# Cross attention on eight cores: another order of the steps in three engines' queues

## The chip, the cores and the metric

The kernel runs on one Trainium2 chip, the same program on 8 cores, each on its own 2 of the 16 batch elements; the cores exchange nothing. The metric is the device time of one execution, in microseconds, of the slowest core. Profiles are of one execution, and of the slowest of its cores (core 2 here).

## What is computed

Two transformer layers, each an attention and a mixture of experts, all with residual sums, in float32:

```python
x = x + _L0_xattn_ref(_layernorm(x), ctx, ctx, gamma)
x = x + _L0_ffn_ref(_layernorm(x), ...)
x = x + _L1_xattn_ref(_layernorm(x), ctx, ...)
x = x + _L1_ffn_ref(_layernorm(x), ...)
```

The change lies in the third line. For 128 tokens of 256 channels per batch element and 8 groups of heads of 128 channels it computes

```python
q, qx = ln(fp8_linear(ln_out, wq)), ln(fp8_linear(ln_out, wqx))     # two heads of each in a group
k, v = ln(fp8_linear(ln_out, wk)), fp8_linear(ln_out, wv)           # one head of each in a group
kx, vx = ln(cond @ w_k), cond @ w_v                                 # from the context
cat = concat(softmax(q k^T / sqrt(128)) v, softmax(qx kx^T / sqrt(128)) vx)
out = fp8(cat / proj_smooth) @ wproj * (proj_in_scale * proj_w_scale)
```

where `fp8` clips to 448, rounds to bfloat16 and then to float8 e4m3.

## The kernel before, in words

Each engine has one program, and its instructions run in the order in which they are written; between engines there are counting semaphores only. The stages follow one another: attention a (steps by head), experts b, cross attention c with tag `"c"` (the function `attention` with `cross` true), causal attention d (the same function, other branches), experts e. The weights come through a ring of 16 slots. GpSimd issues a load of each chunk to the upper part (`Weights.load`, L196), ScalarE writes the negative of its bfloat16 part to the lower part (`Weights.negate`, L210), and GpSimd issues a second load that adds the chunk onto it (`Weights.lower`, L219), so that upper and lower together hold the weight to twice the precision. The tables `LOADS`, `LOWERS` and `NEGATES` say in which step which chunk has its turn. In stage c the negations of steps 0 to 10 are of 1280 columns, those of steps 11 to 15 of 1536, 1024, 1536, 1024 and 1536.

Stage c has 16 steps u: 8 groups of heads by 2 batch elements. A step is a chain that passes through all engines:

- TensorE `project_q`, `project_kv` (L1323, 24 products); ScalarE `evac_q` (L1419, bank of q to `qs`), `evac_kv` (L1426)
- VectorE `statistics(0)` of the four q heads (L1489, waits for `q_out` of `evac_q`), `statistics(1)`, `aggregate` (L1499), `variance` (L1507)
- GpSimd `root`: variance to the power of -0.5 (L1256, `ca_rstd`)
- VectorE `normed` (L1515, `ca_nq`), TensorE `turn_qk` (L1336, 6 transposes), ScalarE `evac_qk` (L1446, four instructions)
- TensorE `scores` (L1347), VectorE `minimum` (L1540, `ca_nmax`), ScalarE `exps` (L1435, four exponentials with their sums), VectorE `reciprocal` (L1547), GpSimd `scale` (L1237, `ca_prob`)
- TensorE `turn_prob` (L1356), ScalarE `evac_prob` (L1459, `ca_probT`), TensorE `weighted` (L1367, probabilities by values)
- VectorE `smoothed` (L1554) and five rounding steps (L1002 to L1006, the last writes `ca_cat`); TensorE `out_proj` (L1382, 8 products into the accumulating bank F)

The helper `ticks` writes the programs as a software pipeline: in tick t it calls each entry (lag, f) of `stages` in the order of the list for step t - lag, if there is such a step. After tick 15 the steps that are left are called in the order of the list `tail`, whose entries (f, n) mean f of step 15 - n. Each engine has its own lists. So ScalarE does in tick t: `evac_q`(t), `evac_kv`(t), `negate`(t), `evac_qk`(t-1), `exps`(t-2), `evac_prob`(t-3). VectorE's tick is: `normed`(t-1), `reciprocal`(t-3), and then `smoothed`(t-5) and the rounding steps of t-5, laid between `statistics`(t), `aggregate`(t), `variance`(t) and `minimum`(t-2). GpSimd's list, which is not changed, is `scale`(t-3), the planned lower and load, `root`(t). After the tail VectorE waits for the last `out_proj` and adds bank F to x (L1592); stage d begins with a norm of it.

Buffers that couple the steps: one bank each for scores, transposed probabilities, weighted sums O and F, so that for example `scores`(u) waits for `exps`(u-1), and `weighted`(u) for `smoothed`(u-1); two slots for `qs`, `prob`, `probT`, `nq`, `qk`, `cat`; five for `kv`.

Of the kernel before, what the change touches and what calls it, by code (L numbers as in the profile page):

```python
# [1164 lines left out]
def attention(k: Kernel, w: Weights, form, t, scope, target, heads=None):  # L1165
# [109 lines left out]
    def _(pe):  # L1275
# [111 lines left out]
                mm.then_inc(f_ok, 1)  # L1387
        project_q, project_kv = project(0), project(1)
        if cross:
            stages = [(0, project_q), (0, project_kv), (1, turn_qk), (2, scores), (3, turn_prob), (4, weighted),  # L1390
                      (6, out_proj)]
            tail = [(scores, 1), (turn_qk, 0), (out_proj, 5), (weighted, 3), (turn_prob, 2), (scores, 0),
                    (turn_prob, 1), (weighted, 2), (out_proj, 4), (out_proj, 3), (weighted, 1), (turn_prob, 0),
                    (out_proj, 2), (weighted, 0), (out_proj, 1), (out_proj, 0)]
        else:
            tail = [(project_q, 0), (project_kv, 0), (turn_qk, 1), (scores, 1), (turn_prob, 2), (turn_qk, 0),
                    (out_proj, 3), (weighted, 2), (scores, 0), (turn_prob, 1), (out_proj, 2), (weighted, 1),
                    (turn_prob, 0), (out_proj, 1), (weighted, 0), (out_proj, 0)]
            stages = [(0, project_q), (0, project_kv), (1, turn_qk), (2, turn_prob), (3, out_proj), (1, scores),
                      (2, weighted)]  # L1400
# [3 lines left out]
    def _(act):  # L1404
# [62 lines left out]
                act.wait_ge(*summed(u - 2))  # L1467
            act.activation(cat[:, u % 2, 0].rearrange("p h q -> p (h q)"), O, ACT.Copy).then_inc(cat_hi, 1)
        if cross:
            stages = [(0, evac_q), (0, evac_kv), (0, negate), (1, evac_qk), (2, exps), (3, evac_prob)]  # L1470
            tail = [(exps, 1), (evac_qk, 0), (evac_prob, 2), (evac_prob, 1), (exps, 0), (evac_prob, 0)]
        else:
            tail = [(concat, 3), (value, 0), (evac_qk, 1), (negate, 0), (evac_prob, 2), (evac_qk, 0), (exps, 1),
                    (concat, 2), (evac_prob, 1), (exps, 0), (concat, 1), (evac_prob, 0), (concat, 0)]
            stages = [(3, concat), (0, value), (1, evac_qk), (2, evac_prob), (0, negate), (1, exps)]
# [3 lines left out]
    def _(dve):  # L1479
# [92 lines left out]

        if cross:
            rounding_steps = [smoothed] + [rounds(i) for i in range(len(ROUND_FP8))]
            stages = [(1, normed), (3, reciprocal), (5, rounding_steps[0]), (0, statistics(0)), (5, rounding_steps[1]),
                      (0, statistics(1)), (5, rounding_steps[2]), (0, aggregate), (5, rounding_steps[3]),
                      (0, variance), (2, minimum), (5, rounding_steps[4]), (5, rounding_steps[5])]
            rounded = lambda n: [(f, n) for f in rounding_steps]
            tail = [(normed, 0), (reciprocal, 2), (minimum, 1), *rounded(4), (reciprocal, 1), *rounded(3)[:4],
                    (minimum, 0), *rounded(3)[4:], *rounded(2)[:4], (reciprocal, 0), *rounded(2)[4:], *rounded(1),  # L1580
                    *rounded(0)]
        else:
            scaled, rotary_q, rotary_k = scale(dve), rotary(0), rotary(1)
            stages = [(2, reciprocal), (2, scaled), (3, second_part), (0, rotary_q), (0, rotary_k), (1, minimum)]
            tail = [(rotary_q, 0), (rotary_k, 0), (reciprocal, 2), (scaled, 2), (second_part, 3), (minimum, 1),
                    (reciprocal, 1), (scaled, 1), (second_part, 2), (minimum, 0), (reciprocal, 0),
                    (scaled, 0), (second_part, 1), (second_part, 0)]
# [102 lines left out]
```

## Time and profile before

| what | us |
|---|---|
| median of 3 runs | 416.36 (399.71, 416.36, 424.25) |
| the profiled execution | 402.19 |
| its span on the slowest core, first to last instruction | 400.4 |
| spans of the 8 cores | 396.0 to 400.4 |
| PE busy in the span | 356.9 (89%) |
| VectorE busy | 282.9 (71%) |
| ScalarE busy | 250.3 (63%) |
| GpSimd busy | 169.5 (42%) |

Times in the rows below are microseconds from the span's start. In a timeline a row is: start, duration, engine, line, operation, output<-inputs, shape, count, and in brackets the idle time before it with the instruction that ended it. Consecutive instructions of one kind are merged into one row. PE is TensorE, DVE is VectorE, ACT is ScalarE, POOL is GpSimd. Instructions of one engine overlap a little, so that the time from one start to the next is often shorter than a duration.

### The profile page before, as it was taken

What the parts mean: (1) busy time and instruction counts of PE and PEld (TensorE: products, weight loads), DVE (VectorE), ACT (ScalarE), POOL (GpSimd) and SP (SyncE); (2) the same over time, 40 slices, a digit from 0 to 9 for tenths busy, and PEclk for the clock granted to TensorE, in tenths of its full rate; (3) what the DMA queues carried; (4) which work ended last, traced back from release to release, by engine and by line L of the source; (5) the groups of instructions that cost most, each with busy time, mean ns of one, the idle gap of its engine ahead of it and who ended that gap; (6) DMA issues with size and microseconds to landing.
All of it is one profiled execution on the core that took longest, in us unless ns stands there. A gap on an engine that the chain in (4) does not pass through costs nothing.

```text
span 400.4 us, 7884 instructions; the slowest of 8 cores (396.0 to 400.4 us)
## 1 busy us (share of the span) xinstructions
PE 356.9 (89%) x2696; PEld 279.6 (70%) x2696; DVE 282.9 (71%) x862; ACT 250.3 (63%) x586; POOL 169.5 (42%) x230
## 2 busy tenths in 40 slices
PE   6899989999998758889999987876889879999996
PEld 3665558888884347778888876444666647888885
DVE  3699668899996666799999999563645546354444
ACT  2665537465556868999999984065867736654331
POOL 3878922232413244765665645264345431310000
PEclk8999989999999887999999999899899998999999
DMA  4999999999996889588586671829999957899000
GB/s 89 124 144 147 144 151 139 153 153 153 151 152 90 124 119 144 72 124 111 74 119 102 94 107 16 128 26 136 152 150 145 134 77 106 116 155 124 2 0 29
DMA packets 20952, 44.81 MB, mean 112 GB/s; under 512 B 4384, under 2 KB 5424, under 8 KB 20912
## 3 DMA queue, kind: packets, MB, share of 16 engines
q0 software_dynamic: 17280, 43.00, 76.6%
q1 hardware_dynamic: 3488, 1.05, 1.5%
q8 instruction: 22, 0.36, 0.4%
q10 hardware_dynamic: 144, 0.26, 0.2%
q14 instruction: 18, 0.15, 0.1%
HBM read 87.03 MB, written 0.26 MB: 218 GB/s over the span
## 4 chain that ended last, share of the span: by engine, by line
PE 33%; issue 21%; DVE 19%; POOL 17%; DMA 5%; ACT 3%; SPq 1%; POOLq 0%; DVEq 0%; ACTq 0%
PE ps L646 14%; PE ps L683 5%; POOL ca_rstd L1256 5%; POOL w_upper L196 4%; DVE ca_nq L1515 4%; POOL w_lower L219 4%; DMA w_upper<-in_e_w 3%; DVE ca_stats L1489 3%; PE ps L1323 2%; DVE ca_y L1554 2%; POOL a_prob L314 2%; PE ps L1382 2%; PE ps L452 2%; PE ps L430 2%; PE ps L1347 1%
## 5 line engine op out<-in xcount | busy, mean ns | idle before, releaser
L646 PE MATMUL ps<-m_XT,w_upper 128*128 128x256 bf16 x512 | 88.3, 278 | 0.2 <-DVE m_XT L737 0.2
L210 ACT ACTIVATE w_lower<-w_upper 128x1536 bf16<-128x1536 bf16 (+2 forms) x52 | 70.1, 1352 | 8.7 <-DMA w_upper<-in_e_w 8.7
L646 PE MATMUL ps<-m_XT,w_lower 128*128 128x256 bf16 x256 | 71.1, 278 | 0.0
L646 PEld LDWEIGHTS ps<-m_XT,w_upper 128*128 128x128 bf16 x512 | 50.9, 100 | 7.8 <-DVE m_XT L737 1.0
L683 PE MATMUL ps<-w_upper,m_hT 128*128 128x256 bf16 x256 | 43.6, 273 | 0.8 <-DVE x L832 0.6
L1323 PE MATMUL ps<-w_upper,ct_xs 128*128 128x256 bf16 (+1 forms) x256 | 36.5, 258 | 3.1 <-DVE ct_xs L1103 2.8
L683 PE MATMUL ps<-w_lower,m_hT 128*128 128x256 bf16 x128 | 34.9, 273 | 0.0
L606 ACT ACTIVATE m_hT<-m_hid 128x512 bf16<-128x512 f32 x32 | 20.0, 626 | 23.7 <-DVE m_hid L798 16.7
L1237 POOL TENSOR_TENSOR ca_prob<-ca_prob,ca_rsum 128x512 f32<-128x512 f32 x16 | 16.8, 1049 | 33.6 <-DVE ca_rsum L1547 33.6
L811 DVE TENSOR_TENSOR m_hT<-m_hid,m_hT 128x512 bf16<-128x512 f32 x32 | 22.0, 687 | 12.7 <-ACT m_hT L606 12.7
L219 POOL DMA_DIRECT2D w_lower<-in_e_w x16 | 14.2, 889 | 38.4 <-ACT w_lower L210 35.4
L1323 PE MATMUL ps<-w_lower,ct_xs 128*128 128x256 bf16 (+1 forms) x128 | 30.0, 258 | 0.0
L1446 ACT ACTIVATE ca_qk<-ps,cs_hw 128x256 f32<-128x256 f32 (+1 forms) x64 | 27.8, 538 | 3.0 <-PE ps L1336 3.0
L1323 PEld LDWEIGHTS ps<-w_upper,ct_xs 128*128 128x128 bf16 x256 | 23.9, 102 | 6.9 <-DVE ct_xs L1103 2.1
L683 PEld LDWEIGHTS ps<-w_upper,m_hT 128*128 128x128 bf16 x256 | 24.9, 98 | 4.6 <-DVE m_hT L811 1.6
L646 PEld LDWEIGHTS ps<-m_XT,w_lower 128*128 128x128 bf16 x256 | 25.5, 100 | 3.5
L219 POOL DMA_DIRECT2D w_lower<-in_b_w x16 | 14.2, 890 | 29.6 <-ACT w_lower L210 28.5
L806 DVE TENSOR_TENSOR m_hid<-ps,m_sig 128x512 f32<-128x512 f32 x16 | 11.1, 691 | 22.2 <-ACT m_sig L598 22.2
L1256 POOL TENSOR_TENSOR ca_rstd<-ca_var,half 128x6 f32<-128x6 f32 x16 | 22.0, 1377 | 10.7 <-DVE ca_var L1507 10.7
L1435 ACT ACTIVATE ca_prob<-ps,ca_nmax 128x128 f32<-128x128 f32 x64 | 22.8, 379 | 5.7 <-DVE ca_nmax L1540 5.7
L1264 POOL TENSOR_TENSOR da_nq<-da_ra,da_rb 128x512 f32<-128x512 f32 (+1 forms) x16 | 14.5, 968 | 23.2 <-DVE da_rb L1531 23.2
L598 ACT ACTIVATE m_sig<-ps 128x512 f32<-128x512 f32 x16 | 9.5, 596 | 23.4 <-PE ps L646 23.1
(230 smaller groups left out, 952.2 us busy)
## 6 DMA issues: line engine op xcount, KB each, us to landing
w_upper<-in_b_w POOLq DMA_DIRECT2D x16, 384.0 KB, 11.1
w_lower<-in_b_w POOLq DMA_DIRECT2D x16, 384.0 KB, 11.1
w_upper<-in_e_w POOLq DMA_DIRECT2D x16, 384.0 KB, 11.0
w_lower<-in_e_w POOLq DMA_DIRECT2D x16, 384.0 KB, 11.8
w_upper<-in_c_w POOLq DMA_DIRECT2D x16, 320.0 KB, 8.5
w_lower<-in_c_w POOLq DMA_DIRECT2D x16, 320.0 KB, 7.2
w_upper<-in_d_w POOLq DMA_DIRECT2D x4, 384.0 KB, 8.1
w_lower<-in_d_w POOLq DMA_DIRECT2D x4, 384.0 KB, 7.8
```

The lines of the kernel that those rows point to most:

```text
L196: pool.dma_start(self.parts[0][:, s, cols], self.chunks[n]).then_inc(self.upper_in[r], 16)
L210: act.activation(self.parts[1][:, s, cols], self.parts[0][:, s, cols], ACT.Copy, scale=-1.0).then_inc(self.negated, 1)
L219: pool.dma_start(self.parts[1][:, s, cols], self.chunks[n], accum_op=ALU.add).then_inc(self.lower_in[r], 16)
L606: act.activation(hT[:, s, 0].rearrange("p f t -> p (f t)"), hid[:, s, :], ACT.Copy).then_inc(h_hi, 1)
L646: mm = pe.matmul(GU[:, 2 * (u % 2) + half, blocks(f)], w.part(a, FIRST + u, at, at + P), XT[:, b, ch, :], start=(ch == 0 and (a, b) == PRO ...
L683: mm = pe.matmul(OUT[:, e % 2 * B + t, 0:D], hT[:, u % 2, b, f, t * P:(t + 1) * P], w.part(a, FIRST + u, at, at + D), start=(part == 0 and ...
L811: dve.tensor_tensor(hT[:, s, 1].rearrange("p f t -> p (f t)"), hid[:, s, :], hT[:, s, 0].rearrange("p f t -> p (f t)"), ALU.subtract).then ...
L1237: eng.tensor_tensor(prob[:, p], prob[:, p], rsum[:, p, :, None].to_broadcast([P, 4, P]), ALU.mult).then_inc(p_ok, 1)
L1256: pool.tensor_tensor(rstd[:, p, :], var[:, p, :], k.half[:, 0:NH], ALU.pow).then_inc(rstd_ok, 1)
L1323: mm = pe.matmul(QKV[:, bank, lo * P:hi * P], tokens(which, xpart, ch, b), weights, start=(ch == 0 and (wpart, xpart) == PRODUCTS[0]), sto ...
L1435: ins = act.activation(prob[:, p, h, :], S[:, h * P:(h + 1) * P], ACT.Exp, bias=nmax[:, p, h:h + 1], scale=-1.0, accum_out=sums[:, p, h:h ...
L1446: ins = act.activation(qk[:, p, a:b, :].rearrange("p h d -> p (h d)"), TQ[:, a // 4, a % 4 * P:(a % 4 + b - a) * P], ACT.Identity, bias=hw ...
```

## The change

On TensorE `out_proj` comes five ticks behind instead of six and stands ahead of `weighted`, which comes three ticks behind instead of four, in the tick of its own transposes, and ends the tick. On ScalarE `evac_prob` goes ahead of `exps`, and `negate` to the end of the tick. On VectorE the roundings come four ticks behind instead of five, in the same places. The tails are written anew to match. No instruction is added or taken away.

```diff
         if cross:
-            stages = [(0, project_q), (0, project_kv), (1, turn_qk), (2, scores), (3, turn_prob), (4, weighted),
-                      (6, out_proj)]
-            tail = [(scores, 1), (turn_qk, 0), (out_proj, 5), (weighted, 3), (turn_prob, 2), (scores, 0),
-                    (turn_prob, 1), (weighted, 2), (out_proj, 4), (out_proj, 3), (weighted, 1), (turn_prob, 0),
-                    (out_proj, 2), (weighted, 0), (out_proj, 1), (out_proj, 0)]
+            stages = [(0, project_q), (0, project_kv), (1, turn_qk), (2, scores), (3, turn_prob), (5, out_proj),
+                      (3, weighted)]
+            tail = [(scores, 1), (turn_qk, 0), (turn_prob, 2), (out_proj, 4), (weighted, 2), (scores, 0),
+                    (turn_prob, 1), (out_proj, 3), (weighted, 1), (turn_prob, 0), (out_proj, 2), (weighted, 0),
+                    (out_proj, 1), (out_proj, 0)]
...
         if cross:
-            stages = [(0, evac_q), (0, evac_kv), (0, negate), (1, evac_qk), (2, exps), (3, evac_prob)]
-            tail = [(exps, 1), (evac_qk, 0), (evac_prob, 2), (evac_prob, 1), (exps, 0), (evac_prob, 0)]
+            stages = [(0, evac_q), (0, evac_kv), (1, evac_qk), (3, evac_prob), (2, exps), (0, negate)]
+            tail = [(exps, 1), (evac_qk, 0), (evac_prob, 2), (exps, 0), (evac_prob, 1), (evac_prob, 0)]
...
             rounding_steps = [smoothed] + [rounds(i) for i in range(len(ROUND_FP8))]
-            stages = [(1, normed), (3, reciprocal), (5, rounding_steps[0]), (0, statistics(0)), (5, rounding_steps[1]),
-                      (0, statistics(1)), (5, rounding_steps[2]), (0, aggregate), (5, rounding_steps[3]),
-                      (0, variance), (2, minimum), (5, rounding_steps[4]), (5, rounding_steps[5])]
+            stages = [(1, normed), (3, reciprocal), (4, rounding_steps[0]), (0, statistics(0)), (4, rounding_steps[1]),
+                      (0, statistics(1)), (4, rounding_steps[2]), (0, aggregate), (4, rounding_steps[3]),
+                      (0, variance), (2, minimum), (4, rounding_steps[4]), (4, rounding_steps[5])]
             rounded = lambda n: [(f, n) for f in rounding_steps]
-            tail = [(normed, 0), (reciprocal, 2), (minimum, 1), *rounded(4), (reciprocal, 1), *rounded(3)[:4],
-                    (minimum, 0), *rounded(3)[4:], *rounded(2)[:4], (reciprocal, 0), *rounded(2)[4:], *rounded(1),
-                    *rounded(0)]
+            tail = [(normed, 0), (reciprocal, 2), (minimum, 1), *rounded(3)[:4], (reciprocal, 1), *rounded(3)[4:],
+                    (minimum, 0), *rounded(2)[:4], (reciprocal, 0), *rounded(2)[4:], *rounded(1), *rounded(0)]
```

## Rows read from the trace of the kernel before

**Rows 1.** Stretch, its length; PE, PEld, DVE, ACT, POOL busy (instructions); PEclk; DMA share; GB/s.

```profile
171.93:231.89 59.96, 58.37 (x535) 52.52 (x534) 58.76 (x271) 55.87 (x161) 36.75 (x39) 1.00 0.73 105
```

**Rows 2.** The chain that ended last: one step of it (start, us, what).

```profile
192.32 1.36 POOL ca_rstd L1256
193.71 0.04 DVE ca_nq L1515
```

**Rows 3.** Timeline of DVE: one step, and statistics of steps 5 and 15.

```profile
171.93 0.86 DVE L1489 BATCH_NORM_STATS2 ca_stats<-ca_qs 128x6 f32<-128x128 f32 x4
...
189.91 0.86 DVE L1489 BATCH_NORM_STATS2 ca_stats<-ca_qs 128x6 f32<-128x128 f32 x4
...
192.14 0.68 DVE L1540 TENSOR_REDUCE ca_nmax<-ps 128x4 f32<-128x512 f32 x1
...
231.89 0.86 DVE L1489 BATCH_NORM_STATS2 ca_stats<-ca_qs 128x6 f32<-128x128 f32 x4
```

**Rows 4.** Timeline of ACT: one step.

```profile
189.64 1.26 ACT L210 ACTIVATE w_lower<-w_upper 128x1280 bf16<-128x1280 bf16 x1
190.80 1.71 ACT L1446 ACTIVATE ca_qk<-ps,cs_hw 128x256 f32<-128x256 f32 x4
192.85 0.37 ACT L1435 ACTIVATE ca_prob<-ps,ca_nmax 128x128 f32<-128x128 f32 x1 [0.35 <-DVE ca_nmax L1540]
...
194.24 0.61 ACT L1459 ACTIVATE ca_probT<-ps 128x512 f32<-128x512 f32 x1
194.71 0.62 ACT L1419 ACTIVATE ca_qs<-ps 128x512 f32<-128x512 f32 x1
```

**Rows 5.** Groups by line and shape, ACT, 171.93 to 231.89: busy, mean ns | idle.

```profile
L210 ACT ACTIVATE w_lower<-w_upper 128x1536 bf16<-128x1536 bf16 x3 | 4.4, 1475 | 0.0
```

**Rows 6.** Timeline of PE: one step.

```profile
189.38 0.87 PE L1336 MATMUL ps<-ident,ca_nq 128*128 128x128 f32 x6
...
190.99 0.60 PE L1356 MATMUL ps<-ident,ca_prob 128*128 128x128 f32 x4
191.42 0.60 PE L1367 MATMUL ps<-ca_probT,ca_kv 128*128 128x256 f32 x2
...
192.29 0.27 PE L1382 MATMUL ps<-w_upper,ca_cat 128*128 128x256 bf16 x1
...
193.16 0.38 PE L1323 MATMUL ps<-w_upper,ct_xs 128*128 128x256 bf16 x2
```

**Rows 7.** Timelines of PE, ACT and DVE in ticks 2 and 3.

```profile
153.67 1.27 PE L1336 MATMUL ps<-ident,ca_nq 128*128 128x128 f32 x6
...
155.35 1.71 ACT L1446 ACTIVATE ca_qk<-ps,cs_hw 128x256 f32<-128x256 f32 x4
...
159.76 0.60 ACT L1419 ACTIVATE ca_qs<-ps 128x512 f32<-128x512 f32 x1
...
160.40 0.87 DVE L1489 BATCH_NORM_STATS2 ca_stats<-ca_qs 128x6 f32<-128x128 f32 x4 [0.31 <-ACT ca_qs L1419]
...
162.32 0.68 DVE L1540 TENSOR_REDUCE ca_nmax<-ps 128x4 f32<-128x512 f32 x1
```

**Rows 8.** Timelines of ACT, PE and DVE behind tick 15, the stage's tail.

```profile
241.34 0.63 ACT L1459 ACTIVATE ca_probT<-ps 128x512 f32<-128x512 f32 x1
...
241.54 1.16 PE L1347 MATMUL ps<-ca_qk 128*128 128x128 f32 x8 [0.92 <-ACT ca_qk L1446]
...
242.77 0.68 DVE L1540 TENSOR_REDUCE ca_nmax<-ps 128x4 f32<-128x512 f32 x1
...
245.94 0.17 DVE L1547 RECIPROCAL ca_rsum<-ca_sums 128x4 f32<-128x4 f32 x1
...
254.80 0.75 DVE L1592 SCALAR_TENSOR_TENSOR x<-ps,cs_proj,x 128x512 f32<-128x512 f32 x1 [1.66 <-PE ps L1382]
```

**Rows 9.** Timeline of PE: the six transposes behind two waits of different length.

```profile
148.50 1.54 PE L1336 MATMUL ps<-ident,ca_nq 128*128 128x128 f32 x6 [3.02 <-DVE ca_nq L1515]
...
165.74 0.87 PE L1336 MATMUL ps<-ident,ca_nq 128*128 128x128 f32 x6 [1.83 <-DVE ca_nq L1515]
```

## The prediction

> **What bounds the kernel now.** I read the stages by stretch first, then the chain that ended last, then the timeline of each engine for one step, and last the two ends of stage c. The change touches stage c alone. From the statistics of step 5 (171.93) to those of step 15 (231.89) [rows 3] there are ten equal steps in 59.96 us: 6.00 a step. In that stretch VectorE is busy for 58.76 and TensorE for 58.37 of 59.96, at the full TensorE clock (1.00), ScalarE for 55.87 [rows 1]. The chain shows what sets the 6.00: GpSimd's power ends at 193.68, and `normed` begins at 193.71 [rows 2]. VectorE has then just done what stands between `variance` and `normed`. So a step is VectorE's own sum, with the power closing the same gap. The change removes no VectorE instruction and leaves the power where it is between variance and `normed`. A gain per step is therefore excluded; what can be gained lies in the two ends of the stage, and what can be lost lies in a wait that VectorE does not have now.
>
> In what follows a step counts from its statistics: s = 189.91 for the step shown [rows 3].
>
> **ScalarE's negation.** Before, the time from `minimum` to the next statistics goes like this. `minimum` ends at 192.14 + 0.68 = 192.82, that is s + 2.91 [rows 3]. `exps` begins at 192.85, 0.03 later; it takes 1.39 to the next start (194.24); `evac_prob` takes 0.47 to the next start (194.71); `evac_q` takes 0.62 and ends at 195.33 [rows 4]. The statistics want it at s + 6.00 = 195.91: 0.58 of slack. After, `evac_prob` stands ahead of `exps`, and the negation stands between `exps` and the next `evac_q`. A negation of 1280 columns takes 190.80 - 189.64 = 1.16 from start to start [rows 4]. The way round is then 2.91 + 0.03 + 1.39 + 1.16 + 0.62 + 0.03 = 6.14, and that is longer than VectorE's 6.00. So VectorE now waits for `q_out` ahead of its statistics, 0.14 each step, and behind it wait everything it does, the roundings included. A negation of 1536 columns lasts 1.475 [rows 5], less the overlap of 0.10 that the 1.26 and 1.16 show: 1.38, way round 6.36. From 1.26 at 1280 and 1.475 at 1536 a column is 0.84 ns, so 1024 columns take 1.05 - 0.10 = 0.95, way round 5.93, hidden under 6.00. Between steps 5 and 15 stand the negations of steps 5 to 14: six of 1280, two of 1536, two of 1024. Sum: 6 x 6.14 + 2 x 6.36 + 2 x 6.00 = 61.56 against 59.96: **+1.60**. Bounds: 0, if `evac_q` gets done in time after all; above, the place of `evac_prob` decides (a rival below).
>
> What the negation's move gives back is little. `evac_qk` could start 1.16 earlier, but it needs `turn_qk`, which ends at 189.38 + 0.87 = 190.25 [rows 6], so that of the 0.55 to 190.80 [rows 4] it gains 0.5, and `exps` behind it waits for `minimum` in any case (0.35 idle, [rows 4]). GpSimd's lowering waits for the negation of the tick before; that ends before `scale` does, so no queue is held up. The weights' loads keep their ticks.
>
> **TensorE's order.** `turn_prob` ends at 190.99 + 0.60 = 191.59, and its evacuation can follow behind `evac_qk`: that starts at 190.28 and takes 1.71, so `evac_prob` starts near 191.9 and ends near 192.5 (0.61, [rows 4]), before `minimum` ends at 192.82. `weighted` waits for it. Behind the waiting `weighted` stand only the next projections, and ahead of it `out_proj` covers 193.16 - 192.29 = 0.87 of the wait [rows 6]. In the new order `out_proj` starts where `weighted` starts now, 191.42, and ends at 192.29, so that TensorE waits 0.2 for `evac_prob`. It has (59.96 - 58.37) / 10 = 0.16 idle a step [rows 1], so its step becomes 6.0 to 6.1, under 6.14. Cost 0, with 0.1 a step as the upper bound if the negation's wait were absent. One lag less for `weighted`, `out_proj` and the roundings costs nothing in itself: each input is a full tick old or, for `weighted`, waited for as above.
>
> **The beginning.** Ticks 0 and 1 are the same but for `negate`(1), which now comes behind `evac_qk`(0). In tick 2 `evac_qk`(1) no longer stands behind a negation: `turn_qk`(1) ends at 153.67 + 1.27 = 154.94, so it starts at 154.98 and not 155.35, 0.37 earlier [rows 7]. `exps`(0), with its table load, ends as much earlier, and what follows it starts at 159.76 - 0.37 = 159.39. That is now `negate`(2), 1.16; `evac_q`(3) comes at 160.55, lasts 0.62, and the statistics of step 3 start at 161.20, not 160.40 [rows 7]: +0.80. Tick 3 has no rounding yet: its `minimum` ends 162.32 + 0.68 - 160.40 = 2.60 behind its statistics [rows 7], so step 4 starts 2.60 + 0.03 + 1.39 + 1.16 + 0.62 + 0.03 = 5.83 later, at 167.03. Tick 4 has a rounding now, so step 5 follows 6.14 later, at 173.17 against 171.93 [rows 3]: **+1.24**. Bounds: +0.4 (the 0.37 kept and the negation hidden in part) to +2.
>
> **The tail.** This is where the change should pay: a rounding fewer for VectorE behind tick 15. But look at TensorE's new tail. `weighted`(13) now stands ahead of `scores`(15), and it waits for `evac_prob`(13), which on ScalarE stands behind `exps`(14) and `evac_qk`(15) as before. That one started at 241.34 and lasted 0.63 [rows 8]. `weighted` is four products in 192.29 - 191.42 = 0.87 [rows 6]. So `scores`(15), which ran at 241.54 [rows 8], can now start at 241.34 + 0.63 + 0.03 + 0.87 = 242.87 in the old count: 1.33 later. `minimum`(15), 242.77 before, comes at 244.0 to 244.1 (1.23 behind the scores before, 1.16 of it their own run, which is a little shorter with no wait in front), and VectorE, which has done rounding 12 by then, stands idle until it. Then 0.68 for it, 0.03, and `exps`(15), which now stands ahead of `evac_prob`(14): 1.39 and 0.1 for its last sum. `reciprocal`(15) follows 0.05 later, at 246.35 against 245.94 [rows 8]: 0.4 later. From there on both kernels do the same, half of rounding 13, roundings 14 and 15, the last `out_proj`, and the addition to x at 254.80 [rows 8]. The rounding saved is spent waiting: **+0.4** rather than minus a rounding. From below: from `reciprocal`(15) to the end of the last rounding VectorE needs 254.80 - 1.66 - 245.94 = 7.20 for 14 instructions, so a rounding of six is about 3; -3 is the lower end. Above, +2.2 (the clock rival).
>
> **The sum.** 1.24 + 1.60 + 0.4 = 3.2. Stages d and e shift with it; d starts from the addition to x. The profiled execution took 402.19 (span 400.4), so I get **405.4 us**. That execution lies 14.17 under the median of the three runs shown (416.36), and these differ by 24.54 for one and the same kernel; beside the median the same sum is 419.6.
>
> **Rivals.** *The clock falls in the tail, 407.2.* With `out_proj` and `turn_prob` done, TensorE stands about 2.1 us (an estimate, from the order of the tail) until `evac_prob`(13). Rows on either side: behind 1.83 us of waiting six transposes took 0.87, behind 3.02 us they took 1.54, half the speed, the lower of the two levels (1.2 GHz instead of 2.4) [rows 9]. If it falls, `weighted`(13) and `scores`(15) take twice their 0.87 and 0.9, both on the way to `minimum`(15): +1.8. The Trainium skill, "TensorE: Matmul & The Clock Gate", section "Part 1: The HAM clock gate (the "warmup" mystery)", says that the slow clock is the default and activity is what releases it, so that an idle stretch gives the full speed up. By that rule the sum would be the 407.2 of this rival; the row behind 1.83 us speaks against it for a wait of this length, the one behind 3.02 us for it.
>
> *The short tail, 400.0.* `evac_q` gets done in time, so that the steps stay at 6.00, and the tail is a rounding shorter: +0.8 - 3.0. For it speaks that VectorE is nearly always busy, so that a rounding taken from the end should count. Against it: both waits that I found follow from the order in which the lists are written.
>
> *Slower by over 2%, 411.3.* If `evac_prob` is not done when `minimum` ends, it too stands on the way from `minimum` to the next statistics: 0.47 more, a step of 6.61. Ten steps with two longer negations give 10 x 0.61 + 2 x 0.22 = 6.5, ticks 3 and 4 give 1.24 + 0.94, the tail 0.4: +9.1. It decides at the 0.3 between 192.5 and 192.82; a later `turn_prob` or `evac_qk` by more than that brings it about. Against it: both depend on `normed`, which shifts with the step.
>
> **How the numbers follow.** Forecast 0.50, with a range of its own from 403.9 to 407.0 (the bounds of the beginning and 0.05 either way in the step); clock 0.25; short tail 0.17; slower 0.08. Faster by over 2% would need 8 us of a stage whose step can't shrink: 0.02, out of the short tail. Slower by over 2%: 0.08. The rest, 0.90, is within 2%, which is about what a measurement of this kernel can tell from no change. The range runs from the short tail, 400, up through 411.3 to 420, since a median taken from runs like those shown would stand at 419.6 for the same sum.
>
> **What would show it.** In the new profile: VectorE idle ahead of `ca_stats` with ScalarE's `ca_qs` as the releaser, about 0.14 a step, and 0.36 behind the negations of 1536; `ca_nmax` as ScalarE's wait still there; steps of 6.14; TensorE's `weighted` waiting about 0.2 for `ca_probT`; in the tail TensorE waiting for `ca_probT` ahead of `weighted`(13), and VectorE idle by 2 us or more ahead of `ca_nmax` of step 15; from step 15's statistics to the addition to x about 23.3 us, against 22.91. Steps of 6.00 with no wait ahead of `ca_stats` would make the main term wrong; steps of 6.6 would make the third rival right; a tail of 20 to 21 us the second.

## The result, and the profile after

The changed kernel takes 406.09 us (median of nine runs, 404.14 to 422.1), the kernel before 415.53 in the same nine rounds (399.67 to 438.36). The medians are not to be compared, since disturbed runs weigh on them unequally; the runs that are left when those are taken out give a ratio of 1.0112, with a 95% interval of [1.0072, 1.0153]. So the change makes the kernel slower, by some 4.5 us of 402.19.

The two profiled cores differ (core 2 before, core 7 after), and a single core turns out to be a poor witness. So I read three starts in VectorE's timeline of each of the eight cores: the statistics (L1489) of steps 0, 5 and 15, and the addition to x (L1592 before, L1591 after). Stage c, in us, falls into the first five steps, ten equal steps and the tail. "+" is after less before:

| | first five | ten steps | tail | stage c |
|---|---|---|---|---|
| before, mean of 8 cores | 28.04 | 59.96 | 22.63 | 110.63 |
| before, its 8 cores | 27.68 to 28.64 | 59.94 to 59.98 | 22.38 to 23.02 | 110.0 to 111.6 |
| after, mean of 8 cores | 30.14 | 62.12 | 23.00 | 115.26 |
| after, its 8 cores | 29.36 to 31.28 | 61.97 to 62.29 | 22.73 to 24.34 | 114.2 to 117.1 |
| + | 2.10 | 2.16 | 0.37 | 4.63 |
| + as forecast | 1.24 | 1.60 | 0.4 | 3.2 |

In stage c the mean of the eight cores grows by 4.63, and the ratio says 4.5: the loss lies in stage c, and none is seen outside it. These two executions show that to a microsecond or two only: ahead of stage c, where the code is the same, the cores after take 0.9 less on average (the statistics of step 0 start at 141.61, not 142.52), and behind it 1.2 less, so that their spans grow by just 2.6. Where the loss lies within stage c is read from the views that follow.

The chain that ended last, core 7 after, one step (start, us, what):

```profile
187.65 0.60 DVE ca_nmax L1540
188.27 0.05 ACT ca_prob L1435
188.54 1.24 ACT ca_prob L1435 x7
189.78 0.65 ACT w_lower L210
190.44 0.39 issue
190.82 0.62 ACT ca_qs L1419
191.44 0.02 issue
191.46 0.87 DVE ca_stats L1489 x4
```

This is the forecast's way round, link by link: minimum, exponentials, negation, evacuation of q, statistics. GpSimd's power and `normed`, which set the step before [rows 2], have gone from the chain in this step. Between 172.83 and 235.00 they stand in it twice only, at 219.05 and 231.40, in the two steps whose negation has 1024 columns.

VectorE's timeline, core 7 after (the statistics of step 5, one step, the statistics of step 15, the tail):

```profile
172.83 0.87 DVE L1489 BATCH_NORM_STATS2 ca_stats<-ca_qs 128x6 f32<-128x128 f32 x4 [0.69 <-ACT ca_qs L1419]
...
191.46 0.87 DVE L1489 BATCH_NORM_STATS2 ca_stats<-ca_qs 128x6 f32<-128x128 f32 x4
192.25 0.38 DVE L1002 TENSOR_SCALAR ca_y<-ca_y 128x512 bf16<-128x512 bf16 x1
...
193.80 0.68 DVE L1540 TENSOR_REDUCE ca_nmax<-ps 128x4 f32<-128x512 f32 x1
...
228.99 0.87 DVE L1489 BATCH_NORM_STATS2 ca_stats<-ca_qs 128x6 f32<-128x128 f32 x4 [0.27 <-ACT ca_qs L1419]
...
235.00 0.86 DVE L1489 BATCH_NORM_STATS2 ca_stats<-ca_qs 128x6 f32<-128x128 f32 x4
...
248.80 0.69 DVE L1540 TENSOR_REDUCE ca_nmax<-ps 128x4 f32<-128x512 f32 x1 [3.99 <-PE ps L1347]
...
259.34 0.75 DVE L1591 SCALAR_TENSOR_TENSOR x<-ps,cs_proj,x 128x512 f32<-128x512 f32 x1 [1.14 <-PE ps L1382]
```

From 172.83 to 235.00 are the ten steps, 62.17 against 59.96 [rows 3]. The wait for `ca_qs` shows behind the long negations (0.27 at 228.99); in the steps with 1280 columns it hardly shows as idle time (the row at 191.46 has no bracket), yet the chain has the evacuation of q in it. Minimum comes 193.80 - 191.46 = 2.34 behind the statistics, and 2.23 before [rows 3]. The 0.11 arises in one row: L1002 takes 0.38, where before it took 0.28:

```profile
190.69 0.28 DVE L1002 TENSOR_SCALAR ca_y<-ca_y 128x512 bf16<-128x512 bf16 x1
```

(VectorE's timeline, core 2 before.) Now the same timeline of core 1 after, a core that was not the slowest:

```profile
141.02 0.87 DVE L1489 BATCH_NORM_STATS2 ca_stats<-ca_qs 128x6 f32<-128x128 f32 x4 [0.85 <-ACT ca_qs L1419]
...
170.40 0.87 DVE L1489 BATCH_NORM_STATS2 ca_stats<-ca_qs 128x6 f32<-128x128 f32 x4
...
244.90 0.69 DVE L1540 TENSOR_REDUCE ca_nmax<-ps 128x4 f32<-128x512 f32 x1 [2.40 <-PE ps L1347]
```

Its first five steps take 29.38, not 30.54, and in the tail VectorE is idle for 2.40 ahead of the last minimum, not 3.99. What separates the two cores is TensorE's clock. TensorE's timeline, core 1 and then core 7 after, at the first `weighted` and at `weighted`(13):

```profile
160.73 0.70 PE L1367 MATMUL ps<-ca_probT,ca_kv 128*128 128x256 f32 x2 [2.03 <-ACT ca_probT L1459]
...
242.84 0.70 PE L1367 MATMUL ps<-ca_probT,ca_kv 128*128 128x256 f32 x2 [1.94 <-ACT ca_probT L1459]
243.37 0.59 PE L1367 MATMUL ps<-ca_probT,x_kv 128*128 128x256 f32 x2
243.80 1.05 PE L1347 MATMUL ps<-ca_qk 128*128 128x128 f32 x8
```

```profile
162.00 0.70 PE L1367 MATMUL ps<-ca_probT,ca_kv 128*128 128x256 f32 x2 [2.03 <-ACT ca_probT L1459]
...
163.79 0.63 PE L1323 MATMUL ps<-w_upper,ct_xs 128*128 128x256 bf16 x2
...
245.15 1.05 PE L1367 MATMUL ps<-ca_probT,ca_kv 128*128 128x256 f32 x2 [1.96 <-ACT ca_probT L1459]
245.99 1.06 PE L1367 MATMUL ps<-ca_probT,x_kv 128*128 128x256 f32 x2
246.84 1.92 PE L1347 MATMUL ps<-ca_qk 128*128 128x128 f32 x8
```

Both cores wait 2.03 us at the first place and 1.94 to 1.96 at the second. Core 1 keeps its speed behind both. Core 7 runs `weighted` and `scores` of the tail at half of it (1.06 instead of 0.59, 1.92 instead of 1.05), and behind the first wait the projections fall too (0.63 for two products that take 0.38 on core 1). The windows of the same 4 us on both cores, which hold the work behind the first wait (on core 7 they begin 0.7 ahead of the wait's end), core 1 and core 7 after (stretch, its length, PE, PEld, DVE, ACT, POOL busy, PEclk, DMA share, GB/s):

```profile
161.30:165.30 4.00, 4.00 (x42) 3.72 (x41) 3.42 (x14) 3.86 (x13) 2.17 (x4) 1.00 0.84 136
161.30:165.30 4.00, 3.29 (x19) 2.57 (x20) 3.09 (x12) 3.32 (x11) 1.77 (x2) 0.77 0.95 124
```

The granted clock is 1.00 in one and 0.77 in the other: partly at 2.4 GHz, partly at 1.2.

### The profile page after: what moved, and what is told of

Read it like the earlier page. It is cut to its first block, busy times and chain, and to the rows that moved or that the text cites. A ratio compares the mean times of both kernels' runs of the same rounds, so it can differ in the third digit from the quotient of the medians.

```text
span 402.7 us, 7884 instructions; the slowest of 8 cores (398.6 to 402.7 us)
## 1 busy us (share of the span) xinstructions
PE 360.6 (90%) x2696; PEld 281.4 (70%) x2696; DVE 284.9 (71%) x862; ACT 251.2 (62%) x586; POOL 169.9 (42%) x230
## 3 DMA queue, kind: packets, MB, share of 16 engines
q1 hardware_dynamic: 3488, 1.05, 1.2%
## 4 chain that ended last, share of the span: by engine, by line
PE 38%; issue 19%; DVE 16%; ACT 12%; POOL 10%; DMA 3%; SPq 0%; DVEq 0%; POOLq 0%; ACTq 0%
PE ps L646 13%; PE ps L683 5%; ACT ca_prob L1435 4%; POOL w_upper L196 3%; DVE ca_stats L1489 3%; PE ps L430 3%; PE ps L1323 3%; POOL w_lower L219 3%; PE ps L1382 3%; DMA w_upper<-in_e_w 3%; PE ps L1347 2%; ACT w_lower L210 2%; PE ps L1367 2%; POOL a_prob L314 2%; DVE ca_nmax L1540 2%
## 5 line engine op out<-in xcount | busy, mean ns | idle before, releaser
L646 PE MATMUL ps<-m_XT,w_upper 128*128 128x256 bf16 x512 | 86.8, 275 | 0.3 <-DVE m_XT L737 0.3
L1323 PE MATMUL ps<-w_upper,ct_xs 128*128 128x256 bf16 (+1 forms) x256 | 38.1, 264 | 3.1 <-DVE ct_xs L1103 2.8
L606 ACT ACTIVATE m_hT<-m_hid 128x512 bf16<-128x512 f32 x32 | 20.0, 626 | 23.6 <-DVE m_hid L798 16.6
L1323 PE MATMUL ps<-w_lower,ct_xs 128*128 128x256 bf16 (+1 forms) x128 | 31.1, 265 | 0.0
L1435 ACT ACTIVATE ca_prob<-ps,ca_nmax 128x128 f32<-128x128 f32 x64 | 22.7, 368 | 10.3 <-DVE ca_nmax L1540 10.2
L1256 POOL TENSOR_TENSOR ca_rstd<-ca_var,half 128x6 f32<-128x6 f32 x16 | 21.6, 1347 | 14.5 <-DVE ca_var L1507 14.5
L806 DVE TENSOR_TENSOR m_hid<-ps,m_sig 128x512 f32<-128x512 f32 x16 | 11.1, 691 | 22.8 <-ACT m_sig L598 22.8
L219 POOL DMA_DIRECT2D w_lower<-in_c_w x16 | 14.5, 909 | 21.9 <-ACT w_lower L210 21.8
```

The source lines that it names most:

```text
L219: pool.dma_start(self.parts[1][:, s, cols], self.chunks[n], accum_op=ALU.add).then_inc(self.lower_in[r], 16)
L606: act.activation(hT[:, s, 0].rearrange("p f t -> p (f t)"), hid[:, s, :], ACT.Copy).then_inc(h_hi, 1)
L646: mm = pe.matmul(GU[:, 2 * (u % 2) + half, blocks(f)], w.part(a, FIRST + u, at, at + P), XT[:, b, ch, :], start=(ch == 0 and (a, b) == PRO ...
L1256: pool.tensor_tensor(rstd[:, p, :], var[:, p, :], k.half[:, 0:NH], ALU.pow).then_inc(rstd_ok, 1)
L1323: mm = pe.matmul(QKV[:, bank, lo * P:hi * P], tokens(which, xpart, ch, b), weights, start=(ch == 0 and (wpart, xpart) == PRODUCTS[0]), sto ...
L1435: ins = act.activation(prob[:, p, h, :], S[:, h * P:(h + 1) * P], ACT.Exp, bias=nmax[:, p, h:h + 1], scale=-1.0, accum_out=sums[:, p, h:h ...
```

## The experiments

My theory after the result: the negation on the way round costs the ten steps; TensorE's new order costs there nothing; a wait of `weighted` costs the two ends, in part through the clock. Rivals: TensorE's order with its late `weighted` sets the step; or VectorE's shorter lag does. Results first, means of the eight cores, and the slowest core's stage c, which the expectations speak of (us):

| kernel | first five | ten steps | tail | stage c | slowest core's | ratio to before, 95% |
|---|---|---|---|---|---|---|
| before | 28.04 | 59.96 | 22.63 | 110.63 | 111.48 | |
| after | 30.14 | 62.12 | 23.00 | 115.26 | 117.05 | 1.0112 [1.0072, 1.0153] |
| e1, negation third | 31.24 | 68.39 | 23.91 | 123.55 | 124.51 | 1.0310 [1.0282, 1.0337] |
| e2, ScalarE's order alone | 29.64 | 62.10 | 22.39 | 114.13 | 114.84 | 1.0096 [1.0061, 1.0131] |
| e3, short negations | 28.37 | 60.55 | 23.66 | 112.58 | 113.09 | 1.0051 [1.0034, 1.0067] |
| e4, scores first | 30.86 | 62.11 | 22.29 | 115.25 | 115.64 | 1.0099 [1.0068, 1.0131] |
| e5, products in the waits | 29.76 | 62.19 | 23.14 | 115.10 | 115.55 | 1.0118 [1.0092, 1.0144] |
| e7, split, scores first | 29.72 | 60.87 | 22.34 | 112.93 | 114.33 | 1.0080 [1.0054, 1.0107] |
| h1, rounding later | 30.34 | 61.95 | 23.20 | 115.50 | 117.10 | 1.0094 [1.0056, 1.0132] |
| g1, weighted between | 28.46 | 59.99 | 22.16 | 110.61 | 111.32 | 1.0003 [0.9984, 1.0023] |
| g2, with products | 28.36 | 59.99 | 21.88 | 110.22 | 109.87 | 0.9984 [0.9967, 1.0002] |

"Slowest core" is the one with the longest span in its profile (for h1 core 1).

**e1: the negation back in the third place.**

```diff
-            stages = [(0, evac_q), (0, evac_kv), (1, evac_qk), (3, evac_prob), (2, exps), (0, negate)]
+            stages = [(0, evac_q), (0, evac_kv), (0, negate), (1, evac_qk), (3, evac_prob), (2, exps)]
```

> The changed kernel with ScalarE's negation back in third place, behind the evacuation of k and v; all else as changed. Theory A (the negation costs because it stands between the exponentials and the next evacuation of q, and nothing else in the step is close): the ten steps from step 5 to step 15 take 60.0 us again, as before the change (59.96), against 62.17 as changed. Theory B (the negation had to go to the end, because the weighted products now wait for the probabilities' evacuation in the same tick): then a chain weighted products 0.87, projections 1.97, evacuation of k and v 0.3, negation 1.16, evacuation of q and k behind the transposes 1.6, evacuation of the probabilities 0.6 closes on itself, 6.5 a step, and the ten steps take about 65 us, the kernel about 3 us slower than as changed (ratio to before near 1.02). I expect B.

Measured: 6.84 a step, ten steps 68.4. The kind was forecast, the size not. The chain of e1 shows why (core 0):

```profile
205.32 1.13 PE ps L1367 x4
206.45 1.99 PE ps L1323 x24
...
208.47 0.02 ACT ca_kv L1426
...
208.75 0.41 ACT w_lower L210
...
209.91 0.57 ACT ca_qk L1446 x2
...
211.49 0.63 ACT ca_probT L1459
...
212.16 1.13 PE ps L1367 x4
```

One turn goes from `weighted` through the projections, the evacuation of k, negation, `evac_qk` and `evac_prob` to the next `weighted`: 212.16 - 205.32 = 6.84, link by link the chain that was expected. The link that was too short in my 6.5 is `weighted`: behind its wait the projections start 1.13 after it, where I had put 0.87; the other 0.08 is spread over the rest. So, with `weighted` at the end of the tick of its transposes, the negation can't stay ahead of `evac_prob`: the move that costs the 2.16 is the smaller of two evils.

**e2: the kernel before, with ScalarE's new list of stages alone.**

```diff
-            stages = [(0, evac_q), (0, evac_kv), (0, negate), (1, evac_qk), (2, exps), (3, evac_prob)]
+            stages = [(0, evac_q), (0, evac_kv), (1, evac_qk), (3, evac_prob), (2, exps), (0, negate)]
```

> The kernel before with ScalarE's new order alone (probabilities' evacuation ahead of the exponentials, negation last); TensorE's and VectorE's lists as before. If the loss per step is the negation on the way from the minimum to the next statistics, the ten steps take 62.0 to 62.3 us, as in the changed kernel (62.17), with VectorE waiting for the evacuation of q ahead of its statistics; ratio to before 1.005 to 1.01. If the loss comes from TensorE's new order (weighted products waiting for the probabilities), the ten steps stay at 59.96 and the ratio at 1.00. The tail stays within 0.5 of the 22.91 of before.

Measured: ten steps of 62.10, as in the changed kernel (62.12), with TensorE's and VectorE's lists of before. The statistics of steps 5 and 15 in VectorE's timeline, core 4:

```profile
172.11 0.88 DVE L1489 BATCH_NORM_STATS2 ca_stats<-ca_qs 128x6 f32<-128x128 f32 x4 [0.74 <-ACT ca_qs L1419]
...
234.27 0.86 DVE L1489 BATCH_NORM_STATS2 ca_stats<-ca_qs 128x6 f32<-128x128 f32 x4
```

ScalarE's list alone makes the ten steps, and the lists of TensorE and VectorE add nothing there. The beginning makes 1.60 of the 2.10 on average, but that is not one cost: on the two cores whose clock holds it is 1.27 (28.96, against 27.69 before), and on the other six the clock falls in or just behind another wait, of 2.81 ahead of the transposes of tick 4. The tail stays at 22.39, so that what the changed kernel loses there comes from the lists of TensorE and VectorE; e4 tells which.

**e3: negations of 128 columns.** The upper parts' other columns are then not negated.

```diff
-            w.negate_planned(act, tag, u)
+            w.negate_planned(act, tag, u, 128 if cross else None)
```

> The changed kernel with the negations of this stage cut to 128 columns: the rest of each lower part is not negated, so the weights of the cross attention and of the stage behind it lack a part. Takes the suspected cost away: if the negation's length is what lengthens the steps, the ten steps go from 62.17 to 60.0 us, VectorE's own sum with the power, and no wait ahead of the statistics is left. If TensorE's wait for the probabilities or something in VectorE's earlier roundings lengthens them, they stay near 62. The tail stays at about 24.3.

Measured: ten steps of 60.55, first five 28.37. That lies between the two numbers expected, 1.57 of the 2.16 gone. Without the negation's length on the way round the step is 6.06, the statistics wait no longer, and the chain goes through GpSimd's power again. Its waits from step 5 on, core 6 (engine and line that waited, and for whom: us in total, times, longest us):

```profile
ACT ca_qs L1420 <- PE ps L1324: 6.8, 9, 0.8
...
PEld ps L1368 <- ACT ca_probT L1460: 3.7, 10, 0.4
```

ScalarE now waits for TensorE, and TensorE still for `ca_probT`: that is the "6.0 to 6.1" that the forecast gave TensorE's new order, hidden under 6.14 in the changed kernel. The tail, whose lists are those of the changed kernel, is longer here (23.66 for 23.00): behind the same wait of 1.94 to 1.96 ahead of `weighted`(13) the clock fell on six cores (tails of 23.3 to 24.3), where in the changed kernel it fell on one.

**e4: in TensorE's tail `scores`(15) ahead of `weighted`(13).**

```diff
-            tail = [(scores, 1), (turn_qk, 0), (turn_prob, 2), (out_proj, 4), (weighted, 2), (scores, 0),
+            tail = [(scores, 1), (turn_qk, 0), (turn_prob, 2), (out_proj, 4), (scores, 0), (weighted, 2),
```

> The changed kernel with one exchange in TensorE's tail: the scores of step 15 ahead of the weighted products of step 13. If the wait for the probabilities' evacuation ahead of those products is what holds up the last minimum, and with it VectorE (3.99 us idle) and the clock, the time from the statistics of step 15 to the addition to x falls from 24.34 to 21.5 to 22 us and TensorE's wait ahead of the scores to about 1.3 us. If VectorE's roundings bound the tail in any case, as the kernel before suggests with 22.91, it falls to 22.9 at best. The ten steps stay at 62.2.

Measured: the tail went to 22.29 on average, but 22.48 on six cores and 21.6 to 21.7 on two (0 and 2), and only these two meet the expectation. VectorE's timeline of core 1, one of the six:

```profile
246.93 0.69 DVE L1540 TENSOR_REDUCE ca_nmax<-ps 128x4 f32<-128x512 f32 x1 [1.04 <-PE ps L1347]
...
258.56 0.75 DVE L1591 SCALAR_TENSOR_TENSOR x<-ps,cs_proj,x 128x512 f32<-128x512 f32 x1 [1.98 <-PE ps L1382]
```

The idle time ahead of the last minimum falls from 2.40 to 1.04, as the order says. But the last `out_proj` takes longer (1.98 until x, where 1.14 is the full clock), since its products run at half the clock. In the first five, where the code is that of the changed kernel, the granted clock from 158 to 172 is 0.88 on seven cores here (31.0 to 31.3 us; 1.00 and 29.25 on core 0), while in the changed kernel the first five are long on four.

**e5: eight products of zeros in each of the two waits,** into banks that nothing reads then, ahead of `weighted`(0) and of `weighted`(13).

```diff
...
+            if u == 0:
+                for _ in range(8):
+                    pe.matmul(ps[:, 6, :], k.still[:, 0:P], k.still[:], start=True, stop=True, skip_group_check=True)
+            weighted(u)
...
```

> The changed kernel with eight products of zeros (about 0.21 us each) into a free bank in each of the two waits of 2 us that TensorE has in it: ahead of the weighted products of step 0, and behind the output products of step 11 in the tail. The waits stay as long as they are, only TensorE isn't idle in them. If the clock's fall behind these waits is what makes tick 4 take 6.88 us instead of 6.14 to 6.24 and the tail 24.34 instead of about 22.9, the time from the statistics of step 0 to those of step 5 falls from 30.54 to 29.8 to 30.0, and the tail to 22.7 to 23.0. If the waits themselves are the loss, both stay. The ten steps stay at 62.2.

Measured: first five 29.4 to 30.1 on all cores, where after had 30.5 to 31.3 on four. `weighted`(0) waits only 0.30, and the granted clock from 158 to 172 is 1.00 on all eight. TensorE's timeline, core 5:

```profile
158.80 1.89 PE L1397 MATMUL ps<-still 128*128 128x512 bf16 x8
160.99 0.70 PE L1367 MATMUL ps<-ca_probT,ca_kv 128*128 128x256 f32 x2 [0.30 <-ACT ca_probT L1471]
...
243.96 1.05 PE L1347 MATMUL ps<-ca_qk 128*128 128x128 f32 x8
```

The tail's scores keep their 1.05 too; but on four cores the clock then fell at the last `out_proj` (tail 23.4 to 23.6 instead of 22.75), which the expectation did not have. The time isn't told apart from the changed kernel's.

**e7: e4's tail, and the negation in two parts.** Columns from 1024 on stand ahead of `exps`, while ScalarE waits for minimum, the first 1024 at the end.

```diff
+        stages = [(0, evac_q), (0, evac_kv), (1, evac_qk), (3, evac_prob), (0, negate_first), (2, exps),
+                  (0, negate_rest)]
...
```

> The changed kernel with the negation in two parts, 1024 columns at the end of ScalarE's tick and the other 256 or 512 ahead of the exponentials, where it waits for the minimum in any case; and with the scores of step 15 ahead of the weighted products of step 13. By the sum of the way from the minimum to the statistics (1024 columns: 5.93) no step waits for the evacuation of q any more: the ten steps take 60.0 to 60.7 us (as with negations of 128 columns, 60.52), the first five about 28.8, the tail about 22.4; the kernel within 0.3% of before. If splitting costs more than it hides, the steps stay above 61.

Measured: ten steps of 60.87, above the 60.0 to 60.7 expected; most steps take 6.07 or less, as in e3. In them 1024 columns at the end of the tick cost no more than 128: the negation's length counts only above what the way round has room for. The beginning missed: 31.04 on core 5, 29.1 to 29.6 on six cores. On core 5 the clock fell behind a wait of 1.81:

```profile
161.35 0.72 PE L1379 MATMUL ps<-ca_probT,ca_kv 128*128 128x256 f32 x2 [1.81 <-ACT ca_probT L1471]
161.89 1.04 PE L1379 MATMUL ps<-ca_probT,x_kv 128*128 128x256 f32 x2
```

Cores 5 and 7 are of this sort, and the metric goes by the slowest: 1.0080, with a mean stage that is 2.3 longer than before (0.6% of 402.19).

**g1: a version without the conflict.** `weighted` stays four ticks behind, but between the two projections, where `ca_probT` is a tick old; the negation is third again; `out_proj` and the roundings keep the new, shorter lags, and the tail has `scores`(15) ahead of `weighted`(13) as in e4.

```diff
-            stages = [(0, project_q), (0, project_kv), (1, turn_qk), (2, scores), (3, turn_prob), (5, out_proj),
-                      (3, weighted)]
+            stages = [(0, project_q), (4, weighted), (0, project_kv), (1, turn_qk), (2, scores), (3, turn_prob),
+                      (5, out_proj)]
...
```

> TensorE has the weighted products four ticks behind, between the projections of q and of k and v, where the probabilities' evacuation is long done and the roundings four ticks behind still find them; the output products stay five behind; ScalarE's negation is back in third place with the probabilities' evacuation ahead of the exponentials; the tail has the scores of step 15 ahead of the weighted products of step 13. No wait within a tick is left, and the negation is off the way from the minimum to the statistics: the ten steps take 59.9 to 60.2 us, the first five about 28.7, the tail about 22.4: 0 to 0.6 us less than before, ratio 0.998 to 1.002. If a rounding one tick earlier costs VectorE something by itself, the steps stay above 60.5.

Measured as expected: ten steps of 59.99, a tail of 21.9 on four cores (22.4 before on five, in each case where the last `out_proj` has the full clock). Neither `ca_qs` nor `ca_probT` is waited for in the steps any more; its waits there, core 6, begin with

```profile
POOL ca_prob L1237 <- DVE ca_rsum L1547: 20.1, 11, 1.8
POOL ca_rstd L1256 <- DVE ca_var L1507: 4.9, 10, 1.2
ACT ca_kv L1426 <- PE ps L1323: 4.4, 10, 0.5
```

The shorter lag of the roundings is therefore no loss, but hardly a gain: on a core whose clock holds it takes 0.5 us off the tail, and the first five, where a rounding now stands a tick earlier, are some 0.35 longer (28.03 to 28.09 on four cores, against 27.69 on five before). The ratio shows neither.

**g2: g1 with six products of zeros behind the `out_proj` of steps 11 and 14.**

```diff
...
+            if u == STEPS - 2:
+                for _ in range(6):
+                    pe.matmul(ps[:, 0, :], k.still[:, 0:P], k.still[:], start=True, stop=True, skip_group_check=True)
...
```

> The same with six products of zeros into a free bank in each of two waits of the tail (behind the output products of steps 11 and 14), so that the clock stays up: the tail 21.4 to 21.9 us, the rest as in the kernel without them, about 1 us less than before, ratio 0.996 to 1.000. If the clock doesn't matter there, the tail is the same as without them.

Measured: the tail is 21.86 to 21.96 on all eight cores, where g1 had 21.9 on four and 22.35 to 22.7 on the other four. The last addition waits 1.14 for `out_proj`, the full clock's time (VectorE's timeline, core 4):

```profile
252.86 0.75 DVE L1600 SCALAR_TENSOR_TENSOR x<-ps,cs_proj,x 128x512 f32<-128x512 f32 x1 [1.14 <-PE ps L1382]
```

Its interval [0.9967, 1.0002] lies below the changed kernel's; against the kernel before it isn't told apart.

**h1: VectorE's roundings one place later,** to find the 0.11 of L1002.

```diff
-            stages = [(1, normed), (3, reciprocal), (4, rounding_steps[0]), (0, statistics(0)), (4, rounding_steps[1]),
-                      (0, statistics(1)), (4, rounding_steps[2]), (0, aggregate), (4, rounding_steps[3]),
-                      (0, variance), (2, minimum), (4, rounding_steps[4]), (4, rounding_steps[5])]
+            stages = [(1, normed), (3, reciprocal), (4, rounding_steps[0]), (0, statistics(0)), (0, statistics(1)),
+                      (4, rounding_steps[1]), (0, aggregate), (4, rounding_steps[2]), (0, variance),
+                      (4, rounding_steps[3]), (2, minimum), (4, rounding_steps[4]), (4, rounding_steps[5])]
```

> The changed kernel with VectorE's rounding instructions each one place later (L1002 behind the statistics of k and kx, L1003 behind the aggregate, L1004 behind variance); nothing else. In the changed kernel L1002 takes 0.37 to 0.40 us instead of 0.28 in just those seven steps whose negation has 1280 columns, where it starts 0.34 to 0.36 behind the start of GpSimd's issue of the second load (L219), and minimum comes 2.34 behind the statistics instead of 2.23. Theory A (the place beside GpSimd's issue costs the 0.10): L1002 now starts some 0.7 behind that issue, takes 0.28, minimum comes 2.23 behind the statistics, steps of 1280 columns take 6.14 and the ten steps 61.5 to 61.7. Theory B (behind a wait of its own VectorE loses 0.1 wherever the rounding stands): minimum 2.34 behind the statistics and ten steps of 62.1 as in the changed kernel. Beginning and tail as in the changed kernel by both, the ratio about 0.001 apart, which the times may not tell.

Measured between the two theories: L1002 takes 0.28 in every step, minimum comes 2.29 behind the statistics, the steps take 6.19, ten of them 61.95 on average (61.92 to 61.98 over the cores, against 61.97 to 62.29). VectorE's timeline, core 1:

```profile
191.50 0.87 DVE L1489 BATCH_NORM_STATS2 ca_stats<-ca_qs 128x6 f32<-128x128 f32 x4 [0.23 <-ACT ca_qs L1419]
...
192.68 0.28 DVE L1002 TENSOR_SCALAR ca_y<-ca_y 128x512 bf16<-128x512 bf16 x1
...
193.79 0.68 DVE L1540 TENSOR_REDUCE ca_nmax<-ps 128x4 f32<-128x512 f32 x1
```

So the 0.10 belonged to the place of L1002 and not to VectorE's wait, as theory A has it; 0.06 of it comes back in the new order, in the rows around L1004. In the changed kernel L1002 is longer where it starts 0.34 to 0.36 behind GpSimd's issue of the second load, and is not at 0.20 to 0.30 (before, e3), at 0.33 or at 0.55 and more; at 0.34 both occur. The changed kernel itself shows what that is worth: of its 48 steps with 1280 columns (six on each core) 12 have L1002 at 0.27 to 0.29 and take 6.14 or 6.15, and 36 have it at 0.37 to 0.40 and take 6.23 to 6.26. Two steps of core 2 after, in VectorE's timeline (the step with 0.38 takes 6.23, the one with 0.28 takes 6.14):

```profile
179.10 0.38 DVE L1002 TENSOR_SCALAR ca_y<-ca_y 128x512 bf16<-128x512 bf16 x1
...
185.33 0.28 DVE L1002 TENSOR_SCALAR ca_y<-ca_y 128x512 bf16<-128x512 bf16 x1
```

What GpSimd does at that moment no row shows. The Trainium skill, "SBUF — State Buffer", section "SBUF: two separate sides", says that GpSimd and some VectorE operations lock each other out of a shared pair of ports, and that the descriptors of a DMA issued from GpSimd's queue are written through it; the 0.38 beside the 0.28 would fit that, but the runs do not tell it from another cause.

## Why the prediction was right or wrong

**The step that failed is the verdict.** I gave 0.90 to "within 2%, which is about what a measurement of this kernel can tell from no change". The comparison resolves much less than 2%: what it shows in place of "no change" is slower, 1.0112, and its interval [1.0072, 1.0153] is 0.8% wide and lies clear of 1. The 2% came from no row, and the one spread that the prediction names, 24.54 us between three runs, is no resolution of a comparison either. The forecast of 405.4 against 402.19 is a ratio of 1.0080, inside the interval; by my own sum the answer should have been "slower". The median of 406.09 lies in the range and near the 405.4, but the nearness is luck: the loss was 4.5 and not 3.2, and the sum started from an execution of 402.19, where the kernel before also took 399.67, 399.71 and 400.12.

**The ten steps: right in kind, a quarter too small** (1.60 for 2.16). The way round, its links and its place in the chain are as written, and e2, e3 and e7 confirm that the negation's length is the term: 62.10 by ScalarE's list alone, 60.55 with 128 columns at the end of the tick, 60.87 with 1024. On core 7 the steps of 1024 columns took 6.02 and 6.01 (forecast 6.00), those of 1536 6.34 and 6.46 (6.36), those of 1280 6.15 to 6.25 (6.14). The mis-sized link is the first, from the statistics to minimum, taken over from before as 2.23 to its start: it became 2.34, as L1002 fell beside GpSimd's issue (h1). Where L1002 kept its 0.28, the step of 1280 columns took the forecast 6.14. The shift moved not only what I costed but also who runs beside whom.

**TensorE's order in the steps: cost 0, right** (e2 against after). Its bound of 6.0 to 6.1 shows bare in e3. The wait for `ca_probT` is longer than the 0.2 forecast (the weight loads of `weighted` wait 3.9 in ten steps of core 7), without an effect on the step.

**The beginning: the term that missed most** (1.24 for 2.10). First, I subtracted 0.37 because `evac_qk`(1) would no longer stand behind a negation [rows 7]. That holds on three cores, the profiled one among them, whose clock was low there (their transposes took 1.22 to 1.27, against 0.88); on the other five `evac_qk`(1) starts within 0.06 of its transposes' end. ScalarE's timeline of core 1 before has it waiting for them, with no negation in its way:

```profile
154.23 1.72 ACT L1446 ACTIVATE ca_qk<-ps,cs_hw 128x256 f32<-128x256 f32 x4 [1.36 <-PE ps L1336]
```

There the full 1.16 of a negation is added by step 3, and the four cores of after whose clock holds take 29.37, 1.68 more than the 27.69 of five cores before. Second, I looked for TensorE's wait ahead of `weighted` in the steps and in the tail, not in tick 3, where it is 2.03: the clock fell behind it on the other four cores, which take 1.2 to 1.9 more, and products in that wait took the fall away (e5).

**The tail: right** (0.4 for 0.37). `weighted`(13) waits 1.94 to 1.96 for `ca_probT` (estimated 2.1), VectorE is idle for 2.40 ahead of the last minimum, and the rounding saved is spent waiting. On cores whose clock holds throughout the tail goes from 22.4 to 22.8, the 0.4 itself; the mean has it by luck, as it mixes in the falls of three cores before and of one after. e4 shows that it is the order: with `scores` first that wait is 1.04.

**The clock rival (0.25) came true on one core of eight,** with about the price named: tail 24.34 against 22.8, +1.5 for +1.8. As the metric is the slowest core, and that core was the slowest, the profile shows the rival and the mean shows the forecast. The count of cores is not fixed: it was six in e3 and two in h1, with the same lists in the tail. **The short tail (0.17)** did not come; g1 shows that its worth is 0.5 and not up to 3, since VectorE waits for TensorE in the tail there too (1.04 ahead of the last minimum on its core 4). **The rival of over 2% (0.08)** did not come: `evac_prob` was done before the minimum (ScalarE still waits for `ca_nmax`, 4.5 in nine of the ten steps of core 7). Its price was also summed too high: with 1024 columns a step would be 6.40 and not 6.61, which makes 410.9 of the 411.3. e1 exceeds 2% by another way round, through TensorE's queue.

## What to carry to other kernels

Before a filler (here a negation) is moved to the end of an engine's tick, follow the loop that runs from the last instruction ahead of it to the first of the next tick: filler in that loop is free up to the loop's slack, and every step is longer by the rest. Here the loop without the negation takes 4.98 of 6.00, a slack of 1.02; a negation of 1.16 made 6.14. Filler ahead of a wait is free only while no other loop runs through it (e1). To shorten a pipeline's lag, put the consumer where its input is already a tick old (g1), not behind its producer in the same tick; and look at the beginning too, which can take back what the tail gains. Read a forecast's price from all cores of the trace where the metric is the slowest, and call it "no change" only against the interval of a comparison, not against the spread of single runs.

## What the runs showed of the hardware

The same wait does not always cost the same clock. Ahead of `weighted`(0) TensorE waited 2.02 to 2.03 on all eight cores of the changed kernel; on cores 1, 2, 5 and 6 the clock stayed at 1.00, on 0, 3, 4 and 7 it fell, at once or up to 1.4 us later. Ahead of `weighted`(13) it waited 1.93 to 1.96 on all eight cores, and the clock fell on one; in e3, with 1.94 to 1.96, it fell on six. Over the kernels, 1.83 us before did not cost it [rows 9] and 1.81 in e7 did on two cores. The Trainium skill, "TensorE: Matmul & The Clock Gate", section "Part 1: The HAM clock gate (the "warmup" mystery)", has an idle stretch give the full speed up; the four cores that fell agree, with their 2.03, and the four that did not fall show that the length of the wait alone doesn't decide here. A program for eight cores whose time is that of the slowest thus pays for a wait that costs other cores nothing.
